# First-layer attention scores: masked full-array matmuls against two heads side by side in 32-row tiles

## The chip, the cores and the metric

The kernel runs on all 8 cores of one Trainium2 chip, as one program without traffic between the cores: cores 0 to 3 take the first batch entry, cores 4 to 7 the second, and each computes 256 of its 1024 query rows. The metric is the device time of the slowest core in microseconds (us).

## The reference

Shapes: x is 2 x 1024 x 128 (batch, tokens, width), all in fp32. The output is x plus two branches of the normalized tokens xn.

```python
x = L0_attn_x
xn = _layernorm(x, axis=-1)
x = x + _L0_attn_ref(xn, ...) + _L0_ffn_ref(xn, ...)

# first branch: 16 heads of 8 columns, rotary positions, softmax over all keys
q = q * cos + rotate_half(q) * sin
k = k * cos + rotate_half(k) * sin
scores = jnp.einsum('bhqd,bhkd->bhqk', q, k) / np.sqrt(HD)
attn = jax.nn.softmax(scores, axis=-1)
out = jnp.einsum('bhqk,bhkd->bhqd', attn, v)

# second branch: 8 heads of 128 columns, 8 experts a head, two chosen for values and two for outputs
gate = (one_hot(top2) * vals[..., None]).sum(-2)
v = jnp.einsum('bshep,bshe->bhsp', xv, gate_v)
att = jax.nn.softmax(jnp.einsum('bhqp,bhkp->bhqk', q, k) * SCALE, axis=-1)
```

The text calls the first branch the first layer and the second branch the second layer, as the kernel's own names do.

## The kernel before, in words

**Stages.** A front (0 to about 39 us) normalizes the tokens, projects them, rotates queries and keys, and splits each rotated value into a high and a low part in fp32r. Then come the maxima of the first layer's scores, then 32 "beats" of the first layer with other work beside them, then eight steps of the second layer.

**The head slots.** The 16 heads are in NG = 4 groups of GH = 4. Within a group, each head owns 32 partitions (SLOT) of a turned tile: row 0 of a slot is for the maximum (the keys hold -1 there), rows 1 to 24 are the high and low parts. `k_t` is [128, group, 1024 keys]. `q_t` is [128, group, head, 256 queries]: for each head a copy of the queries in which the rows of the other three heads are zero, so that one full-array matmul of 128 rows gives one head's scores. The copies are made by multiplying `q_turned` with `head_mask`: group 0 on VectorE (L1059), groups 1 to 3 on GpSimd (`spread`, L378).

**The maxima.** For each group, query tile and head an item ("X", g, t, j) makes two matmuls of 512 keys (`key_maxima`, L776) into a pair of PSUM banks, which VectorE reduces to one column of `max_pad` (L1119); 8 items a group, 32 in all, two pairs of banks in turn. Ten items come before the first beat (between them key turns "K", query forms "F" and projections "Q" of the second layer), the other 22 stand one to a beat in b0 to b21. When a group's eight are done, `turn_rows` (L783) transposes `max_pad`, and ScalarE's `put_rows` (L572) copies one row for each head into `q_t`, four activations of 1x256. Through the -1 in the keys the maximum is then subtracted from the scores.

**A beat** b is (group b // 8, key tile b % 8). TensorE: four matmuls of 128 keys x 256 queries (L927), two for each bank; then the items beside this beat; then `head_products` of the beat before (L912), four 128x32 matmuls from `prob` into four partition ranges of the bank `pv`. ScalarE: two exponentials of 128x512 (L622) into one of the PROBS = 4 slots of `prob`; then `move_output` at the end of a group (L598), the items beside the beat, at b % 8 = 6 `put_rows` of the next group. The scores, the rows and the items K, F, Q, A and T use three single banks in turn.

**What stands beside the beats** is written out in `first_layer_fillers` (L65): X in b0 to b21; K and Q in b5, b8, b11, b14; ("B", g), the turning back of a group's output, in b10, b18, b26; the experts' values of the second layer's first head from b17: "A" (three matmuls of 512, weighed on ScalarE, L586) in b17, b19 and every second beat after, "V" (six matmuls, weighed on VectorE), "M" (maxima of the second layer) and "T" from b20. VectorE's gate arithmetic (`gate_part`, 13 parts) is spread over b0 to b13; its end (L1110) frees GpSimd's three multiplications of the gates (L415 to L417), and the first weighing waits for them (`sparse_made`).

Each engine runs its own list in order and waits by semaphores: `d_filled`/`d_freed` for the pairs of banks, `st_filled`/`st_freed` for the single ones. The item in n-th place may be filled when the item three places (single) or two places (pairs) before it is freed.

## Time and profile before

| what | value |
|---|---|
| median of 3 runs | 309.03 us (308.95 to 309.73) |
| profiled execution, slowest core (core 6) | span 307.6 us |
| spans of the eight cores | 302.5 to 307.6 us |
| median of the runs less the span of the profiled execution | 1.4 us |
| busy share: TensorE matmuls, VectorE, GpSimd, ScalarE | 88%, 80%, 56%, 52% |

The profile gives the span from the first to the last instruction of the profiled execution and no time of its own around it; the fourth line of the table sets it against the timed runs. PE is TensorE's matmuls, PEld its weight loads, DVE is VectorE, ACT ScalarE, POOL GpSimd. "L912" is line 912 of the kernel. A matmul's duration in the trace includes its way through the array, so matmuls that follow each other overlap in it; the time one costs is read from one start to the next.

### The profile page before, as it was taken

The numbers are of one execution on the slowest core, as the hardware profiler recorded it, in microseconds if no ns is written. First come the engines' busy times: TensorE is split into PE (matmuls) and PEld (weight loads), VectorE is DVE, ScalarE is ACT, GpSimd is POOL, SyncE is SP. The second block draws the span as 40 slices with busy tenths as digits, with TensorE's granted clock in tenths as the row PEclk, the third lists the DMA queues.
The fourth block names the chain that finished last, engine by engine and source line by source line (L and its number), as shares of the span: only waits on it lengthen the run. The fifth ranks groups of instructions, "written<-read, shape, count | busy, mean of one in ns | idle before, by whom it ended". The sixth has DMA issues, their size and how long they took to land.

```text
span 307.6 us, 4511 instructions; the slowest of 8 cores (302.5 to 307.6 us)
## 1 busy us (share of the span) xinstructions
PE 271.6 (88%) x1508; PEld 208.8 (68%) x1508; DVE 247.0 (80%) x619; ACT 158.8 (52%) x390; POOL 172.1 (56%) x115
## 2 busy tenths in 40 slices
PE   6459299899999899999989989989989989999953
PEld 5449277565656556788778778778768868788932
DVE  4859959799976464677898898898898898888885
ACT  1024257588796967464653653643643643553500
POOL 8437804603080085079848849849849849558910
PEclk9796859799999999999999999999999999999987
DMA  6830000001000010221021021021011002001000
GB/s 125 149 85 3 0 0 0 2 1 64 6 2 0 0 70 1 67 73 68 1 70 68 0 71 69 0 70 68 0 69 70 0 0 71 1 0 70 0 0 17
DMA packets 7638, 11.03 MB, mean 36 GB/s; under 512 B 2752, under 2 KB 5440, under 8 KB 7616
## 3 DMA queue, kind: packets, MB, share of 16 engines
q1 hardware_dynamic: 7616, 10.75, 12.0%
q8 instruction: 12, 0.20, 0.3%
q14 instruction: 10, 0.08, 0.1%
HBM read 10.62 MB, written 0.13 MB: 35 GB/s over the span
## 4 chain that ended last, share of the span: by engine, by line
PE 66%; DVE 23%; SPq 3%; DMA 3%; ACT 3%; issue 2%; DVEq 0%
PE psum L761 12%; PE psum L763 11%; PE psum L762 11%; PE psum L864 8%; PE psum L927 6%; PE psum L912 6%; PE psum L776 5%; DVE go L1182 3%; DVE v_f L1144 3%; DMA wo_s<-in_wo_t 3%; DVE acc L1144 3%; DVE ctx_lo L1199 2%; DVE m_pad L1171 2%; ACT q_t L572 2%; PE psum L825 2%
## 5 line engine op out<-in xcount | busy, mean ns | idle before, releaser
L586 ACT ACTIVATE prod<-psum,gates 128x128 f32<-128x128 f32 x192 | 54.9, 372 | 54.4 <-PE psum L763 54.4
L1144 DVE SCALAR_TENSOR_TENSOR v_f<-psum,gates,v_f 128x128 f32<-128x128 f32 x256 | 69.5, 342 | 6.5 <-PE psum L763 6.5
L761 PE MATMUL psum<-wv_hi,x_hi 128*128 128x512 f32 x128 | 56.7, 443 | 3.1 <-DVE den L1178 2.1
L763 PE MATMUL psum<-wv_lo,x_hi 128*128 128x512 f32 x128 | 50.4, 394 | 0.0
L762 PE MATMUL psum<-wv_hi,x_lo 128*128 128x512 f32 x128 | 50.3, 393 | 0.0
L1119 DVE TENSOR_REDUCE max_pad<-psum 128x1 f32<-128x1024 f32 x32 | 38.6, 1217 | 9.8 <-PE psum L776 9.4
L622 ACT ACTIVATE prob<-psum 128x512 f32<-128x512 f32 x64 | 34.6, 597 | 15.3 <-PE psum L927 15.0
L393 POOL TENSOR_TENSOR wv_lo<-raw_v,wv_hi 128x1024 fp32r<-128x1024 f32 x8 | 19.4, 2428 | 38.9 <-ACT wv_hi L552 29.6
L1142 DVE TENSOR_SCALAR v_f<-psum,gates 128x128 f32<-128x128 f32 x64 | 19.5, 346 | 24.2 <-PE psum L763 24.0
L1144 DVE SCALAR_TENSOR_TENSOR acc<-psum,go,acc 128x128 f32<-128x128 f32 x128 | 34.5, 342 | 2.4 <-PE psum L763 2.3
L423 POOL TENSOR_TENSOR part<-prod 128x768 f32<-128x768 f32 x16 | 29.5, 1842 | 11.8 <-ACT prod L586 11.8
L440 POOL TENSOR_TENSOR p_sum<-prob 128x1024 f32<-128x1024 f32 x7 | 16.7, 2392 | 30.1 <-ACT prob L644 24.2
L864 PE MATMUL psum<-prob,v_f 128*128 128x256 f32 x128 | 32.5, 378 | 0.0
L761 PEld LDWEIGHTS psum<-wv_hi,x_hi 128*128 128x128 f32 x128 | 24.1, 188 | 11.1 <-DVE den L1178 4.7
L644 ACT ACTIVATE prob<-psum 128x512 f32<-128x512 f32 x32 | 19.2, 605 | 22.0 <-PE psum L763 21.9
L927 PEld LDWEIGHTS psum<-q_t,k_t 128*128 128x128 f32 x128 | 18.0, 193 | 14.8 <-ACT prob L622 5.9
L763 PEld LDWEIGHTS psum<-wv_lo,x_hi 128*128 128x128 f32 x128 | 24.0, 188 | 5.7
L927 PE MATMUL psum<-q_t,k_t 128*128 128x256 f32 x128 | 25.0, 313 | 2.0 <-ACT q_t L572 1.8
L762 PEld LDWEIGHTS psum<-wv_hi,x_lo 128*128 128x128 f32 x128 | 24.1, 189 | 3.8
L864 PEld LDWEIGHTS psum<-prob,v_f 128*128 128x128 f32 x128 | 23.6, 189 | 3.8
L776 PE MATMUL psum<-k_t,q_t 128*128 128x512 f32 x64 | 23.5, 452 | 1.0 <-ACT k_t L515 0.7
L1171 DVE TENSOR_REDUCE m_pad<-psum 128x1 f32<-128x1024 f32 x16 | 19.5, 1218 | 2.2 <-PE psum L825 2.0
(149 smaller groups left out, 527.1 us busy)
## 6 DMA issues: line engine op xcount, KB each, us to landing
raw_v<-in_wv SPq DMA_DIRECT2D x8, 512.0 KB, 3.3
raw_o<-in_wo SPq DMA_DIRECT2D x8, 512.0 KB, 3.2
wqk_s<-in_wqk SPq DMA_DIRECT2D x1, 1024.0 KB, 12.6
x_all<-in_x SPq DMA_DIRECT2D x2, 256.0 KB, 3.3
w_in_s<-in_w_in SPq DMA_DIRECT2D x1, 256.0 KB, 6.1
b_in_s<-in_b_in SPq DMA_DIRECT2D x1, 192.0 KB, 6.2
out<-acc SPq DMA_DIRECT2D x1, 128.0 KB, 1.8
bo_s<-in_bo SPq DMA_DIRECT2D x1, 64.0 KB, 8.7
```

The costliest lines, as they stand in the source:

```text
L423: ins = pool.tensor_tensor(part2[:, :, :, :], prod[:, ts, 0:2, :], prod[:, ts, 2:4, :], ALU.add)
L586: ins = act.activation(prod[:, t, e, :], bank[:, e * P:(e + 1) * P], ACT.Copy, scale=gates[:, col:col + 1])
L622: act.activation(prob[:, b % PROBS, k * HALF:(k + 1) * HALF], drain(("beat", b, k)), ACT.Exp, scale=SCALE1).then_inc(st_freed, 1)
L761: pe.matmul(bank, l_hi, r_hi, start=True, stop=False)
L762: pe.matmul(bank, l_lo, r_hi, start=False, stop=False)
L763: return pe.matmul(bank, l_hi, r_lo, start=False, stop=True)
L776: ins = pe.matmul(bank[:, cols], q_t[:, g, j, t * P:(t + 1) * P], k_t[:, g, cols], start=True, stop=True)
L864: ins = pe.matmul(pv[:, 0:QS], v_f[s % 2][:, t, :], prob[:, (2 * s + k // 2) % PROBS, at:at + QS], start=t == 0, stop=t == NT - 1)
L927: ins = pe.matmul(bank[:, c * QS:(c + 1) * QS], k_t[:, g, t * P:(t + 1) * P], q_t[:, g, 2 * k + c, :], start=True, stop=True)
L1119: ins = dve.tensor_reduce(max_pad[:, g, t, j, 0:1], d_at(n), AX_X, ALU.max)
L1144: ins = dve.scalar_tensor_tensor(out=outs[side], in0=src, scalar=g, in1=outs[side], op0=ALU.mult, op1=ALU.add)
L1171: dve.tensor_reduce(m_pad[:, t, 0:1], d_at(n), AX_X, ALU.max).then_inc(d_freed, 1)
```

## The change

- **Tiles of 32 rows.** `q_t` becomes [128, group, 256] without copies and masks; `head_mask`, `max_pad`, both kinds of spreading and their semaphores go. A head's matmul takes the 32 partitions of its slot from `k_t` and `q_t`.
- **Maxima.** An item is now ("X", g, t, pair, k): two heads by 512 keys, one matmul for each head, in the two banks of a pair. The reduce gives two columns of `half_max`; after a group's eight items one VectorE operation takes the larger of the two key halves and writes it into column 0 of each slot of `qs`, the queries in token layout. `turn_rows` turns `qs` again, and `put_rows` is one activation of 128x256.
- **Scores.** Two beats share two key tiles: beat b makes heads 0 and 1 (b even) or 2 and 3 (b odd) for both tiles, in the order tile 0 of both heads, tile 1 of both heads; each head has its own bank.
- **Products.** `head_products` comes every second beat, with 16 matmuls for two beats.

```diff
-    maxima = [("X", g, t, j) for g in range(NG) for t in range(NQ) for j in range(GH)]
+    maxima = [("X", g, t, pair, k) for g in range(NG) for t in range(NQ) for pair in range(GH // 2) for k in range(2)]
...
-        pool.memset(max_pad[:, :, :, :, :], 0.0).then_inc(blanks_made, 1)
...
-            pool.tensor_tensor(q_t[:, g, :, :], queries, own, ALU.mult).then_inc(q_spread_pool, 1)
...
-            bank = drain(("rows", g))
-            for j in range(GH):
-                ins = act.activation(q_t[j * SLOT:j * SLOT + 1, g, j, :], bank[j * SLOT:j * SLOT + 1, 0:QS], ACT.Copy)
...
+            act.activation(q_t[:, g, :], drain(("rows", g))[:, 0:QS], ACT.Copy).then_inc(st_freed, 1)
...
-            wait(act, prob_used, b - PROBS + 1)
+            wait(act, prob_used, b // 2 - 1)
...
-            bank = room(D_AT["X", g, t, j])
-            for k in range(2):
-                cols = slice(k * HALF, (k + 1) * HALF)
-                ins = pe.matmul(bank[:, cols], q_t[:, g, j, t * P:(t + 1) * P], k_t[:, g, cols], start=True, stop=True)
+            bank = room(D_AT["X", g, t, pair, k])
+            for c in range(2):
+                rows = slice((2 * pair + c) * SLOT, (2 * pair + c + 1) * SLOT)
+                ins = pe.matmul(bank[:, c * HALF:(c + 1) * HALF], q_t[rows, g, t * P:(t + 1) * P],
+                                k_t[rows, g, k * HALF:(k + 1) * HALF], start=True, stop=True)
             ins.then_inc(d_filled, 1)
 
         def turn_rows(g):
-            pe.wait_ge(d_freed, D_AT["X", g, NQ - 1, GH - 1] + 1)
+            pe.wait_ge(max_put, g + 1)
...
+        def head_products(n):
+            g, pair = n // (NT // 2), n % (NT // 2)
+            if pair == 0:
                 pe.wait_ge(o_t_made, g) if g else pe.wait_ge(v_stack_made, 1)
+            pe.wait_ge(st_freed, ST_AT["beat", n, GH - 1] + 1)
+            for c in range(2):
+                t = 2 * pair + c
+                for j in range(GH):
+                    at = (j % 2 * 2 + c) * QS
+                    ins = pe.matmul(pv[j * SLOT:(j + 1) * SLOT, 0:QS], v_st[:, t, g * GH + j, :],
+                                    prob[:, (2 * n + j // 2) % PROBS, at:at + QS], start=t == 0, stop=t == NT - 1)
             ins.then_inc(prob_used, 1)
+
+        def head_scores(b):
+
+            n, g = b // 2, b // NT
+            heads = [b % 2 * 2, b % 2 * 2 + 1]
+            banks = [fill(("beat", n, j)) for j in heads]
+            for c in range(2):
+                t = b % NT // 2 * 2 + c
+                for j, bank in zip(heads, banks):
+                    rows = slice(j * SLOT, (j + 1) * SLOT)
+                    ins = pe.matmul(bank[:, c * QS:(c + 1) * QS], k_t[rows, g, t * P:(t + 1) * P], q_t[rows, g, :],
+                                    start=True, stop=True)
+                    if c:
+                        ins.then_inc(st_filled, 1)
...
-            for k in range(2):
-                bank = fill(("beat", b, k))
-                for c in range(2):
-                    ins = pe.matmul(bank[:, c * QS:(c + 1) * QS], k_t[:, g, t * P:(t + 1) * P], q_t[:, g, 2 * k + c, :],
-                                    start=True, stop=True)
-                ins.then_inc(st_filled, 1)
+            head_scores(b)
             for item in BESIDE[b]:
                 work[item[0]](*item[1:])
-            if b:
-                head_products(b - 1)
+            if b % 2 and b > 1:
+                head_products(b // 2 - 1)
...
-        for j in range(GH):
-            dve.tensor_scalar(q_t[:, 0, j, :], q_turned[:, 0, :], head_mask[:, j:j + 1], None, ALU.mult).then_inc(q_spread, 1)
...
-            ins = dve.tensor_reduce(max_pad[:, g, t, j, 0:1], d_at(n), AX_X, ALU.max)
-            ins.then_inc(d_freed, 1)
+            dve.tensor_reduce(half_max[:, g, k, t, 2 * pair:2 * pair + 2], d_at(n).rearrange("p (j k) -> p j k", j=2), AX_X,
+                              ALU.max).then_inc(d_freed, 1)
+            if (t, pair, k) == (NQ - 1, GH // 2 - 1, 1):
+
+                dve.wait_ge(d_freed, n + 1)
+                halves = [half_max[:, g, i, :, :].rearrange("p t (j a) -> p t j a", a=1) for i in range(2)]
+                dve.tensor_tensor(qs[:, :, g * GH:(g + 1) * GH, 0:1], halves[0], halves[1], ALU.max).then_inc(max_put, 1)
```

## Rows read from the trace of the kernel before

**Rows 1.** The page's forty slices of the span, busy tenths; PEclk is the granted clock.

```profile
PE   6459299899999899999989989989989989999953
...
DVE  4859959799976464677898898898898898888885
...
PEclk9796859799999999999999999999999999999987
```

**Rows 2.** Windows: length, busy PE, PEld, DVE, ACT, POOL (x instructions), TensorE's clock, DMA.

```profile
35.40:45.60 10.20, 8.61 (x33) 7.07 (x33) 7.05 (x9) 4.50 (x7) 1.77 (x1) 0.50 0.00 0
...
52.50:55.90 3.40, 1.70 (x9) 1.33 (x10) 2.29 (x3) 2.70 (x7) 3.34 (x3) 1.00 0.00 0
55.90:59.30 3.40, 3.40 (x17) 1.74 (x16) 2.62 (x3) 1.96 (x4) 2.81 (x2) 0.50 0.02 5
59.30:85.00 25.70, 25.43 (x206) 15.06 (x202) 25.32 (x34) 20.05 (x39) 2.39 (x1) 1.00 0.07 21
85.00:108.00 23.00, 21.84 (x157) 13.35 (x154) 13.61 (x22) 18.90 (x47) 6.53 (x4) 1.00 0.00 1
108.00:127.00 19.00, 18.98 (x144) 11.66 (x137) 10.30 (x36) 11.37 (x27) 10.06 (x7) 1.00 0.08 29
```

**Rows 3.** Timeline ahead of b0: start, duration, engine, line, xcount, [idle before].

```profile
46.35 8.44 DVE L1119 TENSOR_REDUCE max_pad<-psum 128x1 f32<-128x1024 f32 x7 [0.86 <-PE psum L776]
...
53.15 0.38 PE L783 MATMUL psum<-ident,max_pad 128*128 128x128 f32 x2
53.56 1.54 ACT L572 ACTIVATE q_t<-psum 1x256 fp32r<-1x256 f32 x4
55.15 0.74 PE L927 MATMUL psum<-q_t,k_t 128*128 128x256 f32 x4 [1.62 <-ACT q_t L572]
56.68 1.22 DVE L1119 TENSOR_REDUCE max_pad<-psum 128x1 f32<-128x1024 f32 x1 [1.90 <-PE psum L776]
```

**Rows 4.** Groups of VectorE from 56.6 to 86.4: count, busy and mean ns, idle before.

```profile
L1119 DVE TENSOR_REDUCE max_pad<-psum 128x1 f32<-128x1024 f32 x15 | 18.2, 1211 | 2.2 <-PE psum L776 2.1
...
L1127 DVE RECIPROCAL rden<-psum 128x8 f32<-128x8 f32 x1 | 0.2, 201 | 0.0
```

**Rows 5.** Timeline of one beat on TensorE, then L912's durations (ns, min/median/max).

```profile
60.42 0.16 PEld L912 LDWEIGHTS psum<-prob,v_st 128*32 128x32 f32 x8 [0.36 <-ACT prob L622]
60.43 0.64 PE L912 MATMUL psum<-prob,v_st 128*32 128x256 f32 x8
...
60.99 0.54 PEld L927 LDWEIGHTS psum<-q_t,k_t 128*128 128x128 f32 x4 [0.41 <-ACT prob L622]
...
61.46 0.30 PEld L776 LDWEIGHTS psum<-k_t,q_t 128*128 128x128 f32 x2
...
62.13 0.16 PEld L912 LDWEIGHTS psum<-prob,v_st 128*32 128x32 f32 x8 [0.37 <-ACT prob L622]
...
L912 PE MATMUL psum<-prob,v_st x20: 379/403/403, 60.4 to 63.9; 128*32 128x256 f32 x20
```

**Rows 6.** Timeline: the gates on GpSimd, the first weighing on ScalarE, b19's scores.

```profile
85.28 1.31 POOL L415 TENSOR_TENSOR oh<-oh,top 128x640 f32<-128x640 f32 x1 [10.91 <-DVE top L1110]
...
88.04 1.56 POOL L417 TENSOR_TENSOR gates<-oh 128x640 f32<-128x640 f32 x1
...
91.26 1.14 ACT L586 ACTIVATE prod<-psum,gates 128x128 f32<-128x128 f32 x4 [0.24 <-PE psum L763]
...
93.64 0.53 PEld L927 LDWEIGHTS psum<-q_t,k_t 128*128 128x128 f32 x4 [0.41 <-ACT prob L622]
```

**Rows 7.** Timeline ahead of b24: what TensorE waits for, then b24's scores.

```profile
105.54 0.19 PEld L761 LDWEIGHTS psum<-wv_hi,x_hi 128*128 128x128 f32 x1 [1.27 <-ACT q_t L572]
...
108.38 0.53 PEld L927 LDWEIGHTS psum<-q_t,k_t 128*128 128x128 f32 x4 [0.41 <-issue]
```

**Rows 8.** Groups of ScalarE from 88 to 127.4: exponentials, and copies of 128x256.

```profile
L622 ACT ACTIVATE prob<-psum 128x512 f32<-128x512 f32 x33 | 17.9, 599 | 9.1 <-PE psum L927 8.8
...
L598 ACT ACTIVATE o_t<-psum 128x256 f32<-128x256 f32 x2 | 0.8, 384 | 0.3 <-PE psum L912 0.2
```

More of the change, by code:

```diff
@@ L48 @@
 BEATS = NG * NT
+DOUBLE_BEATS = BEATS // 2
 LEAD = 2
@@ L140, in number_fills @@
     for b in range(BEATS):
-        for k in range(2):
-            st["beat", b, k] = len(st)
+        for j in range(b % 2 * 2, b % 2 * 2 + 2):
+            st["beat", b // 2, j] = len(st)
         for item in BESIDE[b]:
@@ L210, in build @@
     ks = sb(front, "ks", [P, NT, NH1, SLOT])
-    qs = sb(front, "qs", [P, NQ, NH1, SLOT])
-    q_turned = sb(front, "q_turned", [P, NG, QS])
+    q_cos, q_sin = sb(front, "q_cos", [P, QS]), sb(front, "q_sin", [P, QS])
     w_in_s = sb(front, "w_in_s", [P, W_IN])
@@ L240, in build @@
     k_t = sb(first, "k_t", [P, NG, S], F32R)
-    q_t = sb(first, "q_t", [P, NG, GH, QS], F32R)
+    q_t = sb(first, "q_t", [P, NG, QS], F32R)
     v_st = sb(first, "v_st", [P, NT, NH1, SLOT])
@@ L341, in _ @@
         pool.memset(v_st[:, :, :, HD1:HD1 + 1], 1.0)
-        pool.memset(m_pad[:, :, :], 0.0)
-        pool.memset(max_pad[:, :, :, :, :], 0.0).then_inc(blanks_made, 1)
+        pool.memset(m_pad[:, :, :], 0.0).then_inc(blanks_made, 1)
         def table(tab, ts):
@@ L371, in _ @@
                            ALU.add).then_inc(v_stack_made, 1)
-        def spread(g):
-            shape = [P, GH, QS]
-            queries = q_turned[:, g, :].rearrange("p (a n) -> p a n", a=1).broadcast_to(shape)
-            own = head_mask[:, :].rearrange("p (j a) -> p j a", a=1).broadcast_to(shape)
-            pool.tensor_tensor(q_t[:, g, :, :], queries, own, ALU.mult).then_inc(q_spread_pool, 1)
-        pool.wait_ge(st_freed, ST_AT["queries"] + 1)
-        for g in range(1, NG):
-            spread(g)
         pool.wait_ge(x_hi_made, 1)
@@ L528, in _ @@
         round_keys(0)
-        act.activation(q_turned[:, :, :].rearrange("p g n -> p (g n)"), drain("queries"), ACT.Copy).then_inc(st_freed, 1)
+        act.activation(q_t[:, :, :].rearrange("p g n -> p (g n)"), drain("queries"), ACT.Copy).then_inc(st_freed, 1)
         round_keys(1)
@@ L618, in _ @@
         for b in range(BEATS):
-            wait(act, prob_used, b - PROBS + 1)
+            wait(act, prob_used, b // 2 - 1)
             for k in range(2):
-                act.activation(prob[:, b % PROBS, k * HALF:(k + 1) * HALF], drain(("beat", b, k)), ACT.Exp,
+                act.activation(prob[:, b % PROBS, k * HALF:(k + 1) * HALF], drain(("beat", b // 2, b % 2 * 2 + k)), ACT.Exp,
                                scale=SCALE1).then_inc(st_freed, 1)
@@ L763, in product, with key_maxima @@
             return pe.matmul(bank, l_hi, r_lo, start=False, stop=True)
[L765 to L769 removed]
+        def key_maxima(g, t, pair, k):
+            if (t, pair, k) == (0, 0, 0):
                 pe.wait_ge(st_freed, ST_AT["K", g, 1] + 1)
[L771 to L776 removed]
+            bank = room(D_AT["X", g, t, pair, k])
[3 more added lines that the diff above has]
+                                k_t[rows, g, k * HALF:(k + 1) * HALF], start=True, stop=True)
             ins.then_inc(d_filled, 1)
         def turn_rows(g):
[L780 removed]
+            pe.wait_ge(max_put, g + 1)
             bank = fill(("rows", g))
             for t in range(NQ):
[L783 removed]
+                ins = pe.transpose(bank[:, t * P:(t + 1) * P], qs[:, t, g * GH:(g + 1) * GH, :].rearrange("p j r -> p (j r)"),
+                                   ident[:, :])
             ins.then_inc(st_filled, 1)
@@ L1013, in _ @@
         q4 = heads(queries)
-        qa, qb = heads(q_turned[:, 0, :].rearrange("p (t n) -> p t n", n=P)), heads(q_turned[:, 1, :].rearrange("p (t n) -> p t n", n=P))
+        qa, qb = heads(q_cos[:, :].rearrange("p (t n) -> p t n", n=P)), heads(q_sin[:, :].rearrange("p (t n) -> p t n", n=P))
         own = slice(0, NQ)
@@ L1054, in _ @@
             split_keys(c)
-        dve.wait_ge(mask_made, 1)
-        dve.wait_ge(st_freed, ST_AT["queries"] + 1)
-        for j in range(GH):
-            dve.tensor_scalar(q_t[:, 0, j, :], q_turned[:, 0, :], head_mask[:, j:j + 1], None, ALU.mult).then_inc(q_spread, 1)
         def cube(a):
```

42 lines of the change are left out of this document (11 added, 31 removed).

## The prediction

> **What bounds the kernel now.** I read the strip of forty slices first [rows 1]. The reader is to see three regions: up to slice 7 no engine is full and TensorE's clock changes between its two levels; slices 8 to 11 show TensorE and VectorE both at 9; from slice 12 on TensorE stays at 8 or 9 and VectorE falls back at first. The first layer's 32 beats (b0 to b31) lie between 55 and 127 us, so I cut that stretch into windows [rows 2]. In 59.3:85.0 (b2 to b14) VectorE is busy 25.32 of 25.70 us and TensorE 25.43: both are full. In 85:108 (b15 to b23) VectorE falls to 13.61 of 23.00, TensorE has 21.84, ScalarE 18.90. In 108:127 TensorE has 18.98 of 19.00 and no other engine more than 11.37. Everything after 127 us is the second layer, which the change does not touch: time won before it is handed on whole, and only that time counts.
>
> Then the timelines. Before b0 stands a bare chain [rows 3]: VectorE's maxima to 54.79, the transposes at 53.15, four one-row activations from 53.56 for 1.54 us (L572), b0's scores at 55.15, and VectorE's next maximum at 56.68 after 1.90 us of idleness. From there VectorE works without a gap until 86.3 us: 15 maxima of 1211 ns, and the gate arithmetic fills the rest [rows 4]. One beat takes TensorE 1.71 us, read between the first weight loads of one line [rows 5]: products 60.42 to 60.99 (0.57), scores to 61.46 (0.47), maxima to 62.13 (0.67), which makes 1.71. So b2 to b14 are paced by VectorE (1.87 us a beat), with TensorE just behind; b24 to b31 by TensorE alone.
>
> **What the change does, part by part.**
>
> *Masks and spreads.* Three GpSimd multiplies, four VectorE multiplies, the mask and one memset go. GpSimd is idle afterwards, waiting for ScalarE; VectorE's multiplies end before the keys are ready. Zero. The first maxima (39.6 to 52.4 us) run partly at half clock (0.50 in 35.4:45.6, [rows 2]), where a pair side by side streams in half the time, but each now stands between full-array transposes and pays two changes of array shape. I take zero; bounds from the rest of the bare chain: 1 us won, 2 us lost if the clock rises later.
>
> *put_rows.* Four activations of 1.54 us become one of 128x256, which takes 384 ns in the o_t group [rows 8]: 1.15 us less each. Ahead of b0 it is all on the path. Ahead of b24 it is too: ScalarE's four activations hold TensorE for 1.27 us until 105.54 [rows 7]. Ahead of b8 and b16 VectorE hides it.
>
> *The added maximum.* Once per group VectorE waits for its own last reduce and takes a maximum of 8 columns, priced by the 128x8 reciprocal, 0.20 us [rows 4]. The first falls in the bare chain but beside the two lead items; groups 1 and 2 fall into VectorE's full stretch: 0.4 us lost. Behind that wait on VectorE are the next gate part and maximum; TensorE's turn_rows waits for it, with b7's scores behind it. From there to the next maximum being ready is about 1.6 us, against 1.86 us of work VectorE still holds. Zero, and 0.6 us each if the clock is low.
>
> *TensorE's work.* Column counts stay; what changes is how many matmuls run together, and weight loads between them. The best row for a tiled array is the products' own: eight matmuls of 128x32 span 0.64 us and the single one lasts 379 to 403 ns, so the second round of four starts 0.24 us after the first [rows 5], although 256 full-array columns take 0.115 (scores: 0.47 for four). After the second round it is 0.33 us (0.57 minus 0.24) until the next shape's weights load. So a tiled round costs 0.24 us, a last one 0.33, entering a shape some 0.11. Scores become two rounds (0.48 against 0.47: nothing); a maximum of 512 columns becomes one round, 0.24 plus 0.11 for the longer stream = 0.35, against 0.56 (the maxima's 0.67 less 0.11 for the change into columns); products for two beats in one go are 3 x 0.24 + 0.33 = 1.05 against 1.14. Two plain beats cost 2 x (0.48 + 0.35) + 1.05 = 2.71 and 0.11 for the entry = 2.8 against 3.42. The other end: rows that overlap fully, loads included, give 0.12 a round of scores and 0.23 a maximum, about 2.0 for two beats. In 108:127 every beat has a full-array filler between scores and products, and there two beats cost 2 x (0.24 + 0.33) + 0.11 + 0.11 + 1.05 = 2.41 against 2.28 now: 0.5 us lost over eight beats, or 1.4 won at the other end. I take 0.1 lost. The Trainium skill, TensorE: Matmul & The Clock Gate, Part 3, says that matmuls of different row groups start about 4 ns apart and that a weight load passes a running matmul only where the row group differs. The 0.24 us rounds agree with the second half; by the first alone the optimistic end would hold.
>
> **The sum, along the path.**
> 1. b0 1.15 us earlier; scores, maximum and hand-over after it take about 1.15 us instead of 1.53 (56.68 minus 55.15), so VectorE starts some 1.5 us earlier. Less 0.4 for the two added maxima: the gates' arithmetic ends 1.1 us earlier. TensorE at 1.4 us a beat no longer matters in b2 to b14, which remain at VectorE's 1.87: the 0.3 us a beat won there is worth nothing.
> 2. GpSimd's three gate multiplies (85.28 to 89.60) then end at 88.5, and the first weighing of experts on ScalarE, now 91.26, starts there [rows 6]: this dependence is what is late next. TensorE reaches b18 early and then waits: b19's scores need that weighing's bank and then b18's first exponential [rows 8], 88.5 + 1.14 + 0.6 = 90.3 with the hand-over, against 93.64 now: 3.3 us won.
> 3. b19 to b24 take 14.74 us now (93.64 to 108.38). Minus 1.27 of stall, plus 0.25 (three maxima at -0.2, two entries and the wider product groups at the prices above): 13.7, so b24 starts at 104.0, 4.4 us earlier. ScalarE's own load in 85:108 is 18.90 less 2.3 for rows in 23 [rows 2], so it is close but not the bound.
> 4. b24 to b31: 0.1 lost. 4.3 us.
> 5. The clock. In 52.50:55.90 TensorE was busy 1.70 of 3.40 us, and the next window had 0.50 of the clock; at 55.9:59.3 fully busy at 0.50, it came back to 1.00 [rows 2]. With less streaming in b0 to b18 and a wait before b19, such drops become likely. While VectorE paces they cost nothing; I charge 0.8 us for one at b19.
> Net 3.5 us: 307.6 becomes 304.1 of span. The span lies 1.4 us under the median of 309.03, and I leave that distance: 305.5.
>
> **Rivals.**
> A. *Row tiles overlap fully.* For it: the two heads use different rows and banks. Against: the products' second round. b19 to b24 then lose another 5 x 0.24 + 3 x 0.12 = 1.6, b24 to b31 1.5 more, and the hand-overs before b0 some 0.3: 302.0.
> B. *The half clock comes to the streams themselves.* Mechanism: with half the rows working and TensorE waiting for VectorE, the clock goes to 1.2 GHz in b0 to b18 and has not returned when the expert products of b19 to b23 start; each us streamed there takes two. About 11 us of b15 to b23 is streaming; if half of it is slow, 5.5 us more: 311.0. It decides as soon as over 4.3 us of streaming is slow. For it: the drop at 55.9 after a half-idle stretch. Against: two full-array streams a beat from b19. The Trainium skill (same page, Part 1) says the clock is halved by default and released by activity; by that rule alone a less active array risks this, and the drop at 55.9 agrees.
> C. *Changes of shape eat it.* Where I count 0.11 an entry and 0.09 more for an exit, a full pipeline drain of 0.22 each (0.33 less 0.11) would apply: in b15 to b31 two row-to-full changes and one back per two beats are new, so 8.5 x 3 x 0.1 to 0.2 = 2.5 to 5, on average 3: 308.4, no change. The Trainium skill, TensorEngine Tiling (Array Packing), Key Properties, says changing the tiling mode drains the engine; the gaps round the products agree (0.11 in, 0.33 from round to load).
> D. *The change does less than it says*: pairs run one after the other, each behind its own load at 0.24 us. Scores then cost 0.96 a beat instead of 0.48; over the 13 beats from b19 that is 6.2 us, more than the 4.3 won: 311 or more. The products' four that start together speak against it.
>
> **Chances.** Forecast 0.52, A 0.20, C 0.13, B 0.10, D 0.05. A measurement of this kernel tells 0.3%, 0.9 us, from no change. Faster (under 308.1): forecast, A, and 0.05 of C = 0.77. Slower (over 310.0): B and D = 0.15. Same: the rest of C, 0.08. Range: from A with the front's 1 us to the upper side of C, 301.0 to 309.8; B and D are left out.
>
> **What would show it.** Right: b0's scores about 1.1 us after the transposes instead of 2.0; VectorE still full until some 85 us; the first weighing right behind GpSimd's gates near 88.5; b19 near 90, b24 near 104, the second layer behind the last beat as long as now (about 180 us). Scores' second pair 0.24 us after the first says forecast, 0.12 says A. Clock under 1.00 in windows between 89 and 120 says B; gaps over 0.3 us between scores and fillers say C. I am wrong if VectorE is idle between b2 and b14, if b24 to b31 take over 20 us, or if the first maxima end later than 52.4.

## The result and the profile after

The changed kernel takes 320.25 us (median of 4 runs, 319.62 to 321.79) against 309.31 beside it (4 runs): a ratio of 1.0368, 95% interval 1.0335 to 1.0401. It is slower by 3.7%; the forecast was 305.5 us and faster. In some executions of any kernel the cores of one die show a lower clock and the time is longer; times of experiments below are medians of the runs without that (here 320.63 us), and so are the ratios. The spans of the eight cores now run from 307.4 (core 1) to 318.8 us (core 2); before they lay within 5.1 us.

The strip of the slowest core, to be laid over [rows 1]:

```profile
PE   7667998897878888899989989989989989999954
...
DVE  5769547974983743367699798798798798788985
...
PEclk9697655555696897999999999999999999999977
```

Counted from 0, PE has lost its nines between slices 9 and 16, DVE falls to 3 and 4 in four of the slices 12 to 16, and the granted clock stays at 5 in slices 5 to 9. The windows of [rows 2], the same stretches and 45.60:52.50:

```profile
35.40:45.60 10.20, 10.20 (x35) 6.79 (x34) 5.24 (x5) 2.86 (x7) 0.00 (x0) 0.50 0.00 0
45.60:52.50 6.90, 6.90 (x22) 3.83 (x22) 3.99 (x4) 4.92 (x8) 4.82 (x3) 0.50 0.00 0
...
59.30:85.00 25.70, 22.75 (x151) 11.35 (x148) 19.38 (x25) 14.46 (x27) 2.36 (x1) 0.50 0.07 22
85.00:108.00 23.00, 18.73 (x151) 10.57 (x147) 14.71 (x24) 14.27 (x32) 6.47 (x4) 0.85 0.00 1
108.00:127.00 19.00, 15.44 (x109) 9.07 (x111) 9.30 (x26) 11.80 (x31) 6.13 (x4) 0.91 0.08 28
```

In 59.3:85.0, where VectorE was to stay full, it works 19.38 us instead of 25.32, and TensorE has the clock at 0.50 instead of 1.00. Two things are to be seen in them. First, the half clock: it is granted from 34 to 85 us without a break on this core, and it holds while the profile shows TensorE busy all the time (10.20 of 10.20 and 6.90 of 6.90). That busy time includes each matmul's way through the array: of the 0.72 us from the pair of maxima at 45.41 to the next matmul at 46.13, the columns take 0.43, the spacing that 512 columns have at the half clock in `rates` below. Second, idle time where the clock is back: in 108:127 TensorE works 15.44 of 19.00 us at 0.91, before 18.98.

How much of 30 to 130 us each core spends at 1.2 GHz, and its span: 27.3 us and 307.4, 37.5 and 310.5, 37.6 and 310.3, 37.6 and 311.2, 47.8 and 314.5, 47.8 and 315.2, 54.6 and 317.7, 61.4 and 318.8; before 9.6 to 13.7 us on every core. All cores run the same program, and the more half clock a core has, the later it ends; I read the 11.4 us between the ends as the clock's.

The scores' starts, read from L908, against the steps of the prediction:

| | forecast | core 2 | core 0 |
|---|---|---|---|
| b0 | 54.0 | 54.0 | 53.2 |
| first weighing (L568) | 88.5 | 97.8 | 93.4 |
| b19 | 90.3 | 99.6 | 95.2 |
| b19 to b24 | 13.7 | 16.7 | 14.0 |
| b24 to b31 | 15.6 | 18.1 | 16.7 |
| b31 to the end | 184.5 | 184.5 | 184.5 |
| span | 304.1 | 318.8 | 310.5 |

The miss in the span of core 2 is 318.8 less 304.1 = 14.7 us: 9.3 of it are there at b19, 3.0 come up to b24 and the rest up to b31, so all of it lies between b0 and b31.

The timeline of core 0 around b17 and b18 shows the idle time. Here the clock is full:

```profile
88.45 1.54 POOL L403 TENSOR_TENSOR gates<-oh 128x640 f32<-128x640 f32 x1
...
91.00 1.07 PE L895 MATMUL psum<-prob,v_st 128*32 128x256 f32 x16
92.13 0.38 ACT L580 ACTIVATE o_t<-psum 128x256 f32<-128x256 f32 x1 [2.35 <-PE psum L895]
92.42 1.08 ACT L604 ACTIVATE prob<-psum 128x512 f32<-128x512 f32 x2
93.37 1.16 ACT L568 ACTIVATE prod<-psum,gates 128x128 f32<-128x128 f32 x4
93.61 0.33 PEld L908 LDWEIGHTS psum<-q_t,k_t 32*128 32x128 f32 x4 [2.02 <-ACT prob L604]
```

The products of b14 and b15 are the last thing in b17 (91.00). ScalarE's copy of the group's output (`move_output`, L580) stands in ScalarE's list behind b16's exponentials, ahead of b17's, and has waited 2.35 us for them. Behind it queue b17's exponentials (92.42) and the first weighing (93.37), and behind the exponentials b18's scores, for which TensorE idles 2.02 us. The gates had been done since 90.0. It repeats at b8 and b24: on this core the waits of ScalarE for L895 are 3 and add up to 6.4 us.

```profile
ACT prob L604 <- PE psum L908: 17.7, 26, 2.0
...
ACT o_t L580 <- PE psum L895: 6.4, 3, 2.4
```

In the kernel before, on its core 0, the same wait (L598 for L912) is one of 0.2 us.

One thing went better than forecast. Timeline of VectorE ahead of the key turns, before and then after:

```profile
25.55 0.68 DVE L1032 TENSOR_TENSOR tok<-xn,turn_b 128x512 f32<-128x512 f32 x1
...
30.85 2.27 DVE L1032 TENSOR_TENSOR tok<-xn,turn_b 128x512 f32<-128x512 f32 x1
33.04 4.68 DVE L1039 TENSOR_TENSOR ks<-tok,ks 128x512 fp32r<-128x512 f32 x2
```

```profile
30.22 0.69 DVE L1022 TENSOR_TENSOR tok<-xn,turn_b 128x512 f32<-128x512 f32 x1
30.83 0.69 DVE L1029 TENSOR_TENSOR ks<-tok,ks 128x512 fp32r<-128x512 f32 x1
31.69 0.69 DVE L1029 TENSOR_TENSOR ks<-tok,ks 128x512 fp32r<-128x512 f32 x1 [0.17 <-ACT ks L497]
34.52 1.23 DVE L1101 TENSOR_REDUCE half_max<-psum 128x2 f32<-128x1024 f32 x1 [2.13 <-PE psum L754]
```

The same three operations took 2.3 us each before, and the trace of before has both sizes itself: L1032 takes 0.68 us for the first half of the keys and 2.27 for the second, which runs beside this on GpSimd:

```profile
30.67 6.50 POOL L378 TENSOR_TENSOR q_t<-q_turned,head_mask 128x1024 fp32r<-128x1024 f32 x3
```

Each of VectorE's lasted as long as one of GpSimd's (6.50 / 3 = 2.2). The change removes the spreads; the keys are split by 32.4 instead of 37.7, and the first maximum is reduced at 34.52 instead of 40.92. But the maxima that follow stand at the half clock and lose what was won, so that b0 starts at 54.0 on core 2: the forecast's own number, by luck, since two effects that it did not have cancel.

The Trainium skill, SBUF — State Buffer, Who interferes with whom, states that a VectorE instruction with two SBUF inputs contends with a GpSimd instruction that reads SBUF, and that one in a two-port mode contends with GpSimd too, where the loser is held for the whole instruction. The 2.3 us against 0.69 here agree with the first. The masks further down (6.05 us against 1.13) agree with the second, though no trace shows which mode they ran in.

### The profile page after: what moved, and what is told of

Its sections match the earlier page's. It is cut to its first block, busy times and chain, and to the rows that moved or that the text cites. A ratio compares the mean times of both kernels' runs of the same rounds, so it can differ in the third digit from the quotient of the medians.

```text
span 318.8 us, 4518 instructions; the slowest of 8 cores (307.4 to 318.8 us)
## 1 busy us (share of the span) xinstructions
PE 279.7 (88%) x1508; PEld 207.9 (65%) x1508; DVE 241.2 (76%) x618; ACT 154.5 (48%) x378; POOL 164.3 (52%) x111
## 4 chain that ended last, share of the span: by engine, by line
PE 67%; DVE 20%; ACT 4%; DMA 3%; SPq 3%; issue 2%; DVEq 0%; ACTq 0%
PE psum L743 13%; PE psum L745 11%; PE psum L744 11%; PE psum L844 8%; PE psum L895 7%; PE psum L908 5%; PE psum L754 4%; DVE v_f L1131 3%; ACT prob L604 3%; DVE go L1169 3%; DMA wo_s<-in_wo_t 3%; PE psum L727 2%; DVE ctx_lo L1186 2%; PE psum L697 2%; DVE m_pad L1158 2%
## 5 line engine op out<-in xcount | busy, mean ns | idle before, releaser
L568 ACT ACTIVATE prod<-psum,gates 128x128 f32<-128x128 f32 x192 | 54.9, 372 | 53.7 <-PE psum L745 53.6
L743 PE MATMUL psum<-wv_hi,x_hi 128*128 128x512 f32 x128 | 58.8, 459 | 1.7 <-DVE den L1165 1.7
L1101 DVE TENSOR_REDUCE half_max<-psum 128x2 f32<-128x1024 f32 x32 | 38.9, 1220 | 17.8 <-PE psum L754 17.8
L745 PE MATMUL psum<-wv_lo,x_hi 128*128 128x512 f32 x128 | 51.2, 400 | 0.0
L744 PE MATMUL psum<-wv_hi,x_lo 128*128 128x512 f32 x128 | 51.1, 399 | 0.0
L379 POOL TENSOR_TENSOR wv_lo<-raw_v,wv_hi 128x1024 fp32r<-128x1024 f32 x8 | 19.4, 2425 | 45.5 <-ACT wv_hi L538 35.4
L426 POOL TENSOR_TENSOR p_sum<-prob 128x1024 f32<-128x1024 f32 x7 | 16.7, 2390 | 30.1 <-ACT prob L626 24.3
L908 PE MATMUL psum<-q_t,k_t 32*128 32x256 f32 x128 | 20.5, 403 | 12.7 <-ACT prob L604 11.1
L908 PEld LDWEIGHTS psum<-q_t,k_t 32*128 32x128 f32 x128 | 13.1, 242 | 26.8 <-ACT prob L604 19.5
L895 PE MATMUL psum<-prob,v_st 128*32 128x256 f32 x256 | 22.3, 479 | 0.0
L754 PE MATMUL psum<-k_t,q_t 32*128 32x512 f32 x64 | 21.6, 679 | 0.7 <-ACT k_t L501 0.7
```

Of the source, the lines that this page charges most:

```text
L568: ins = act.activation(prod[:, t, e, :], bank[:, e * P:(e + 1) * P], ACT.Copy, scale=gates[:, col:col + 1])
L743: pe.matmul(bank, l_hi, r_hi, start=True, stop=False)
L744: pe.matmul(bank, l_lo, r_hi, start=False, stop=False)
L745: return pe.matmul(bank, l_hi, r_lo, start=False, stop=True)
L754: ins = pe.matmul(bank[:, c * HALF:(c + 1) * HALF], q_t[rows, g, t * P:(t + 1) * P], k_t[rows, g, k * HALF:(k + 1) * HALF], start=True, st ...
L895: ins = pe.matmul(pv[j * SLOT:(j + 1) * SLOT, 0:QS], v_st[:, t, g * GH + j, :], prob[:, (2 * n + j // 2) % PROBS, at:at + QS], start=t == ...
```

## The experiments

Theory when they were made: two costs, the late products and a half clock that the 32-row streams bring on. Rivals: changes of array shape, the tiles' own rates, and banks awaited in pairs. Ratios are to the kernel before, run beside each.

**The tiles by themselves.** `rates` leaves the whole computation out and streams matmuls without any wait on other engines: stretches of full-array matmuls, and between them 32-row matmuls of one, two and four slots, of 256 columns, column tiles, and an alternation.

```diff
+        full(60)
+        rows(60, 1)
+        full(60)
+        rows(60, 2)
...
```

> This kernel leaves the whole computation out: on all eight cores TensorE runs streams of matmuls from loaded data without waits, and the output is a copy of PSUM. Stages, each behind 60 full-array matmuls of 512 columns: 60 single 32-row matmuls; 60 pairs in two row groups; 60 fours in four row groups (all 512 columns); 80 pairs of 256; 60 fours of 128x32 column tiles of 256; then 20 changes between one full-array matmul and a pair, and 20 changes between two fours of column tiles and a pair. Theory clock (32-row tiles count for less activity, so that TensorE falls to 1.2 GHz although it is never idle): the granted clock stays 1.00 in the full-array stretches and falls to 0.50 inside the stages with one or two row groups. Rival (only idleness of TensorE counts, the kernel's waits brought the clock down): 1.00 in every stage. On the costs of a tile: if weights are loaded beside another group's matmul, a pair of 256 columns starts every 0.12 us; if not, every 0.24 us. A change of shape costs 0.1 to 0.2 us by the products' rows of the kernel before.

Windows of core 0: one slot at a time (30 to 42), two side by side (60 to 72), four (88 to 100), the alternation of a full-array matmul with a pair (182 to 196):

```profile
30.00:42.00 12.00, 12.00 (x30) 9.12 (x29) 0.00 (x0) 0.00 (x0) 0.50 0.00 0
60.00:72.00 12.00, 12.00 (x105) 10.41 (x106) 0.00 (x0) 0.00 (x0) 1.00 0.00 1
88.00:100.00 12.00, 12.00 (x216) 10.54 (x218) 0.00 (x0) 0.00 (x0) 1.00 0.01 1
...
182.00:196.00 14.00, 14.00 (x32) 5.50 (x30) 0.00 (x0) 0.00 (x0) 0.51 0.00 0
```

With one slot at work the clock is 0.50 on all eight cores, with two or four 1.00 on all eight, and in the full-array stretch ahead (10 to 20 us) 1.00 on all eight too; in the alternation it is 0.51 to 1.00, by core. The one-slot stream has no hidden pauses: before the clock fell, its 512 columns started every 0.227 us, as full-array matmuls do, and at the half clock every 0.427. So the theory holds for one slot and not for two, which it had also named; the rival, 1.00 in every stage, is out. At full clock a pair of 512 columns starts every 0.228 us, as a full-array matmul does (0.229), and a pair of 256 every 0.12: the slots overlap wholly, the lower end of what was expected. The alternation on core 3, at full clock:

```profile
178.71 0.19 PEld L204 LDWEIGHTS psum<-xr 128*128 128x128 f32 x1 [0.25 <-issue]
178.72 0.49 PE L204 MATMUL psum<-xr 128*128 128x512 f32 x1
179.14 0.18 PEld L211 LDWEIGHTS psum<-xr 32*128 32x128 f32 x2 [0.24 <-issue]
179.14 0.50 PE L211 MATMUL psum<-xr 32*128 32x512 f32 x2
```

Starts lie 0.43 us apart instead of 0.23: each change of shape costs 0.20 us. So both the gain of pairs and the price of changing are real, and the half clock can come without idleness. But the changed kernel works with pairs, and a stream of pairs keeps 1.00: this run shows that thin work can lower the clock, not that it is what lowered it in the kernel.

**The two suspects, alone and together.** `early_products` gives the products of two beats in the first beat in which they can run, at the end of the beat after; `full_rows` lets scores and maxima use all 128 rows (without masks, so its scores are sums over four heads); `early_full` does both; `warm_maxima` adds two full-array matmuls ahead of each pair of maxima. The first hunk is `early_products`, the second `full_rows` (the same in scores and maxima).

```diff
-            if b % 2 and b > 1:
+            if b % 2 == 0 and b:
...
-                rows = slice((2 * pair + c) * SLOT, (2 * pair + c + 1) * SLOT)
+                rows = slice(0, P)
```

> One line is changed from the kernel after: the products of beats 2n and 2n+1 are issued in beat 2n+2 instead of 2n+3. Theory late products (ScalarE's move_output of a group stands behind products that come a beat later than before, so exponentials and then TensorE wait, 2.02 us each at b18 and b26 of the kernel after): three group ends lose about 2 us each, some also in clock, so the time falls by 4 to 7 us to 313 to 316 us, and the waits of 2 us before the scores of b10, b18 and b26 are gone. Theory clock alone: the time moves by less than 1 us.

> The kernel after with the 32-row tiles taken back to 128 rows in scores and maxima: order, banks, products and put_rows stay. The queries are not masked, so every head's scores become the sum over its group's four heads and the output is not the reference's; the instruction counts and sizes are those of the kernel after. Theory clock: the clock is that of the kernel before, and with only late products left, the time is 312 to 315 us. Theory shapes (changes between row tiles, column tiles and the full array cost more than the pairs give back): also faster, but with the clock of the kernel after in 35:52. Rival (waits alone, late products and both banks awaited at once): no change, 318 to 321 us.

> Both edits on the kernel after: products one beat earlier, and 128 rows instead of 32 in scores and maxima (unmasked queries, so every head's scores are the sum over four heads and the output is not the reference's). Each alone gave 310.1 us against 320.3. If late products and the thin row tiles (by way of the clock) are separate costs, the two add up: 300 to 303 us. If they are one cost seen twice (late products make TensorE idle, idleness lowers the clock), 307 to 310 us.

> Added to the kernel after: ahead of the two 32-row matmuls of each maxima item, two full-array matmuls of 512 columns into the same banks, whose results are overwritten; nothing else changes. Theory clock (the change thinned TensorE's activity, and 34 to 85 us run at 1.2 GHz on the slow cores): with the streaming of the kernel before put back, the clock is back at 1.00 by 46 us and for most of b0 to b23, and the time falls to 311 to 315 us although work was added. Rival (TensorE's work and waits, the clock is a side effect): 32 x 0.46 us of added streaming is paid where TensorE paces, 320 to 328 us.

| | us | ratio, interval |
|---|---|---|
| `early_products` | 310.13 | 1.0029, 1.0006 to 1.0053 |
| `full_rows` | 310.13 | 1.0028, 1.0003 to 1.0053 |
| `early_full` | 301.36 | 0.9739, 0.9726 to 0.9752 |
| `warm_maxima` | 327.63 | 1.059, 1.0537 to 1.0642 |

Each edit gives back 3.4% (1.0368 less 1.0029 or 1.0028), both give 6.3%: the two costs nearly add, and together they are more than the loss. `early_products` and `full_rows` both brought more than expected. `full_rows` cleans the clock (half clock for 3 to 10 us between 30 and 130 us on each core, after: 27 to 61) and keeps the waits at the groups' ends (ScalarE's wait of L580 on core 0: 7.1 us in three). The windows of `early_full`, its slowest core:

```profile
35.40:45.60 10.20, 9.87 (x57) 8.24 (x55) 9.38 (x9) 7.07 (x13) 1.90 (x1) 0.91 0.00 0
59.30:85.00 25.70, 23.97 (x194) 15.28 (x193) 23.54 (x33) 18.26 (x38) 8.91 (x5) 1.00 0.07 21
```

Its b0 starts at 45.8 on core 0, 7.4 us ahead of the same core after: that is about what the half clock cost in the front. The changed kernel itself bears it out: its core 1, the only one with the clock at 1.00 from 29 to 46 us, starts b0 at 46.5, the other seven at 52.8 to 54.0. And one core of `early_products` (core 4) had only 20.5 us of half clock: its span is 298.5, as short as those of `early_full` (297.5 to 299.5), with every change of array shape still in it. So of the two things that `full_rows` takes away, the clock is the one that costs. What lowers the clock is less clear. Two heads' matmuls side by side have half the rows at work, and they also take half the time of two full-array ones; `full_rows` undoes both at once, so thin rows and shorter streams stand as rivals, and no run parts them. In `warm_maxima` the theory missed (311 to 315 us) and the rival's 320 to 328 holds: the clock rose (1.00 in 35.4:45.6 and 0.76 in 59.3:85.0 on its slowest core) with every row tile still in place, and the added streams cost more than it gave.

**The late products, from both sides.** `late_move` leaves the products late and moves only ScalarE's copy of a group's output one beat back; `before_pairs_late` puts the late pairs into the kernel before. The hunk is that of `late_move`.

```diff
-            if b % NT == 0 and b:
+            if b % NT == 1 and b > 1:
                 move_output(b // NT - 1)
```

> The kernel after with ScalarE's move_output at the end of a group issued one beat later (behind the exponentials of b9, b17, b25 instead of b8, b16, b24); the products stay where they are. Theory late products by way of move_output: the waits of 2 us before the scores of b10, b18 and b26 vanish and the time falls to 310 to 314 us, most of what issuing the products earlier gave. Rival (late products hurt by holding the slots of prob or by their place on TensorE): less than 2 us.

> The kernel before with products for two beats in one group of 16 and issued in the odd beat 2n+3, as in the kernel after; matmuls full-array and masked, spreads where they were. It puts late products alone on the kernel before. Theory late products: three group ends of about 2 us each are lost, less what the paired products save (about 1 us by before_spread_pairs against before_spread): 312 to 316 us. Rival (late products hurt only together with the low clock): 308 to 310 us.

`late_move` takes 310.6 us (1.0022, 0.9986 to 1.0057): moving three copies of 0.38 us wins 10 us, as much as issuing the products earlier, which shows that the damage of the late products is done through this wait. ScalarE's waits on core 0, in the changed kernel 6.4 us, are in `late_move`:

```profile
ACT o_t L580 <- PE psum L895: 2.2, 3, 1.0
```

The waits themselves shrink by 4.2 us; the half clock shrinks too, to 20 to 44 us a core from 27 to 61, so part of the 10 us comes by way of the clock, and how much was not parted. `before_pairs_late` takes 312.73 us (1.0094, 1.0062 to 1.0127), within its expectation, and its waits of the copy are as long (6.5 us in three on core 0). So late pairs hurt there too, but by 0.9%, or some 1.3% against early pairs, which win 0.4% in the kernels below, not 3.4. In the changed kernel TensorE waits for both banks before a beat's first scores; in the kernel before the first two need one bank. The half clock is another candidate: it lasts 10 to 17 us a core there, 27 to 61 in the changed kernel. That either makes the difference is argued; it was not tried.

**The front.** `before_spread` only delays GpSimd's spreads in the kernel before until the keys are split; `before_spread_pairs` adds paired products, issued early. `front_full` is `early_products` with masked full-array maxima for group 0; `early_keep` is `early_products` with 28 and 4 full-array warming matmuls between the key turns instead of 12 and 2. The hunk is that of `before_spread`.

```diff
         pool.wait_ge(st_freed, ST_AT["queries"] + 1)
+        pool.wait_ge(k_lo_made, 2)
```

> The kernel before with one wait added: GpSimd's three spreads of the queries start only when VectorE has split the keys. Theory contention (in the kernel before, VectorE's key sum and key splits took 2.27 and 2.3 us while GpSimd worked on the spreads, in the kernel after 0.69 us without them): sum and splits take 0.7 us, the first keys are turned 4 us earlier, and the time falls by 2 to 5 us to 304 to 307 us. Rival (the long operations have another cause, or the spreads come too late for group 1): no change or slower, 309 to 312 us.

> The kernel before_spread (spreads behind the key splits, masked full-array matmuls, four-row put_rows) with products for two beats in one group of 16 matmuls, issued without delay in the even beat after. By the trace two groups of eight cost 1.14 us and one of 16 costs 1.05, plus one entry of 0.11 less; with half the changes of array shape 0.2 us per two beats where TensorE paces (b15 to b31): 1 to 2 us faster than before_spread. Rival (the group comes in one lump between scores and delays exponentials): equal or up to 2 us slower.

> The kernel after with two edits: products issued one beat earlier, and the maxima of group 0 (the eight before the first beat) with masked queries and 128 rows again, the masks multiplied on VectorE between the key split and the first maximum; groups 1 to 3 and all scores keep 32-row tiles. Theory clock at the front (in early_products the cores whose clock was at 1.00 from 29 to 46 us had b0 at 46 us and a span of 298.5, the others b0 at 52 to 55 and 302 to 307): the maxima before b0 run at 1.00 on nearly all cores, b0 starts at 46 to 48 us on all, 301 to 304 us. Rival (the beats' own row tiles cost the rest of the clock and the time between 60 and 100 us): 305 to 309 us.

> The kernel early_products with more of the transposes that keep TensorE busy while it waits for the keys: 28 instead of 12 before the first key turn, 4 instead of 2 before the second. Theory clock at the front: TensorE enters the maxima at 1.00 on more cores, b0 moves from 52 to 55 us towards 47, 302 to 307 us. Rival (the row-tiled maxima lower the clock by themselves): no change, 308 to 311 us.

| | us | ratio, interval |
|---|---|---|
| `before_spread` | 308.04 | 0.996, 0.9944 to 0.9976 |
| `before_spread_pairs` | 307.47 | 0.9922, 0.9903 to 0.9941 |
| `front_full` | 306.16 | 0.9869, 0.9826 to 0.9913 |
| `early_keep` | 308.4 | 0.9949, 0.992 to 0.9978 |

`before_spread` fell short of its theory (304 to 307), and paired products added 0.6 us where 1 to 2 were expected. In both kernels the collision only moved: VectorE's four masks now ran beside the spreads and took 6.08 us on the core read in each, against 1.13 before. In the other two the rivals' ranges hold (305 to 309, 308 to 311). Their b0 starts at 45.6 to 48.2 us (`front_full`) and 43.0 to 49.0 (`early_keep`), where `early_products` has it between 45.4 and 55.3. The latest b0 comes 7 and 6 us earlier, yet only 4 and 2 us of that reach the end: `front_full` still has the clock at 0.61 in 48:96 on its slowest core. So the half clock does not come from the front alone; it also comes in the beats.

**What tiled scores are worth.** `maxima_full` is `early_products` with masked full-array maxima in all groups, so that of the change's row tiles only the scores remain. In `maxima_full_apart` GpSimd's masks wait for VectorE's; `maxima_full_keep` adds the 28 and 4 warming matmuls. `before_apart_pairs` is the kernel before with the same front and paired, early products, and without any row tile; `before_apart_pairs_12` takes its warming back to 12 and 2, `before_apart_keep` its pairing. The hunks are those of `before_apart_pairs`, the waits that count the products following suit.

```diff
         pool.wait_ge(st_freed, ST_AT["queries"] + 1)
+        pool.wait_ge(q_spread, GH)
...
-            keep_warm(12 if k == 0 else 2)
+            keep_warm(28 if k == 0 else 4)
...
-            if b:
-                head_products(b - 1)
+            if b % 2 == 0 and b:
+                head_products(b // 2 - 1)
```

> As front_full, but the maxima of all four groups use masked queries and 128 rows (GpSimd makes the masks of groups 1 to 3 behind the key splits); only the scores are in 32-row tiles. Theory clock in the beats: with the maxima's streaming back, the clock is 1.00 from about 37 to 290 us on all cores as in early_full, and the time is that of early_full, 300 to 303 us. Rival (row-tiled scores among full-array work cost their changes of shape, 0.2 us each by the stream measurement, twice a beat): 303 to 306 us.

> The kernel after, with products one beat earlier and the maxima as masked full-array matmuls, so that only the scores and products run in tiles; here GpSimd's multiplications for groups 1 to 3 start only after VectorE's four for group 0. If the two engines slow each other there (four masks took 6.05 us side by side), the masks are back near 1.1 us each, b0 starts near 47 to 48 us instead of 52.2, and the gap between 306.6 and the 301.4 us of the unmasked version is mostly this: 302 to 304 us. Rival: the gap is the tiled scores themselves (half clock in b0 to b8, changes of shape); then b0 comes earlier but the time stays at 305 to 307.

> The same with the warming matmuls before the key turns raised from 12 and 2 to 28 and 4. If TensorE's clock in the bare front still costs something there, 0.5 to 1.5 us less than without them; if the masks were all of it, no difference, or up to 1 us more for the added streams.

> The kernel before with full-array scores and maxima, GpSimd's spreads after VectorE's masks, products paired and issued early, and 28 and 4 warming matmuls. If the front's contention and clock carry what is left, 303 to 306 us, under the 307.5 of the version without the wait for the masks; within 1 us of the version with tiled scores if the tiles by themselves are worth nothing; 2 us or more above it if a tiled score or the single activation for the rows is worth something.

> The kernel before with GpSimd's spreads behind VectorE's masks and paired early products, warming matmuls left at 12 and 2. The version with 28 and 4 took 301.45. If the spreads' place carries the 6 us between 307.5 and 301.5, this one stands at 302 to 303; if the clock between key turns and first maxima carries them, at 305 to 307, with half clock after 30 us in the records.

> The kernel before with GpSimd's spreads behind VectorE's masks and 28 and 4 warming matmuls, products beat by beat as before. If paired products are worth the 0.4% that they brought beside the other placing of the spreads, 302.5 to 303; if nothing once the front is short, 301.5.

| | us | ratio, interval |
|---|---|---|
| `maxima_full` | 306.59 | 0.9903, 0.9868 to 0.9937 |
| `maxima_full_apart` | 308.69 | 0.9992, 0.9965 to 1.0019 |
| `maxima_full_keep` | 307.55, all six runs (300.33 to 308.78) | none: runs too scattered |
| `before_apart_pairs` | 301.45 | 0.9735, 0.9713 to 0.9756 |
| `before_apart_pairs_12` | 302.2 | 0.9768, 0.9752 to 0.9784 |
| `before_apart_keep` | 302.49 | 0.9779, 0.976 to 0.9799 |

`maxima_full` came above both of its ranges, 300 to 303 and 303 to 306. The masks, VectorE's timeline in `maxima_full` (core 0) and then in `maxima_full_apart` (core 0):

```profile
33.56 6.05 DVE L1070 TENSOR_SCALAR q_m<-q_t,head_mask 128x256 fp32r<-128x256 f32 x4
```

```profile
31.73 1.13 DVE L1070 TENSOR_SCALAR q_m<-q_t,head_mask 128x256 fp32r<-128x256 f32 x4
```

The two engines are apart, b0 starts at 45.2 to 48.9 us where `maxima_full` had 46.6 to 52.2, and the time is 2 us worse, against the first theory's 302 to 304 and above the rival's 305 to 307 as well. The rival's mechanism, that the gap is the tiled scores, fits better: the half clock grew, from 3 to 14 us a core in `maxima_full` to 10 to 31. Why it grew when the masks were moved is not shown. Between 30 and 130 us, half clock and span core by core in `maxima_full_apart`: 9.5 us and 297.4, 10.3 and 299.4, 20.4 and 303.9, 20.4 and 304.4, 23.9 and 304.6, 27.2 and 308.0, 30.7 and 307.8, 30.7 and 308.5. In `before_apart_pairs_12`, the same front, warming and pairing without tiles, it is 0 to 10.2 us and 297.5 to 300.9. That pair of kernels prices the tiled scores with what belongs to them (the order of the scores, both banks awaited, one activation for the rows): 308.69 against 302.2, 2.2% by the ratios. Window 59.3:85.0 of the slowest core, in `maxima_full_apart` and then in `before_apart_pairs`:

```profile
59.30:85.00 25.70, 25.70 (x134) 13.55 (x134) 18.41 (x25) 12.46 (x25) 2.36 (x1) 0.58 0.06 21
```

```profile
59.30:85.00 25.70, 23.72 (x192) 15.45 (x190) 23.20 (x31) 19.61 (x43) 8.91 (x5) 1.00 0.07 21
```

The first is busy without a pause at 0.58 of the clock; the second has pauses and 1.00. On core 6, where `maxima_full_apart` and `before_apart_pairs_12` both have 9.5 us of half clock, they end at 297.4 and 297.5. More cores say a little more for the tiles. Over the kept runs, the cores whose mean clock is 0.965 to 0.976 have a mean span of 297.0 us in `maxima_full_apart` (16 cores) and of 298.6 in `before_apart_pairs_12` (30). So at the same clock the tiled kernel is 1 to 2 us shorter; what it loses, it loses on the cores whose clock falls, and the slowest core sets the time. The one run of `maxima_full_keep` in which no core's mean clock is under 0.96 took 300.33 us, the other five 305.8 to 308.8.

Best is `before_apart_pairs`, without row tiles and computing all of the reference: 301.45 us, 2.65% below the kernel before and better than its expected 303 to 306. `before_apart_pairs_12` and `before_apart_keep` came within their first theories. The wait of GpSimd behind VectorE's masks stands in all three `before_apart` kernels; taking the warming away costs 0.3%, taking the pairing away 0.4%, so by subtraction the wait carries the rest, some 2%. It was not run alone.

## Why the prediction was wrong

Two terms of the sum failed. The place of the product groups was priced at nothing, and undoing it gives back 3.4%, some 10 us. The clock was charged 0.8 us, and undoing what lowered it gives back 3.4% too. A third term, "Zero" for masks and spreads, hid two effects that cancelled. The steps one by one:

- **Masks and spreads, "Zero" and the bare front.** Wrong twice, with opposite signs. GpSimd's spreads were not hidden: VectorE's key arithmetic took 4.9 us longer beside them (2.27 + 4.68 against 3 x 0.69) and the key turns came later by it. And the maxima in pairs did not profit from it: they ran at the half clock to b0, at a price of 7.4 us (core 0, 53.2 against 45.8). I had named the clock here as 2 us at most.
- **put_rows.** Right. After, one activation takes 0.38 us at 53.54, and b0's scores start 1.17 us behind the transposes (52.81 to 53.98) where they started 2.00 behind.
- **VectorE as the pace of b2 to b14 (step 1).** It fell: 19.38 of 25.70 us busy. At half clock a beat takes TensorE longer than the 1.87 us of VectorE: b0 to b12 took 31.0 us on core 2 against 24.0 in the kernel before.
- **The gates and the first weighing (step 2).** The dependence was named rightly and was not what came last. The first weighing followed the gates by 3.4 us on core 0, behind ScalarE's copy and b17's exponentials.
- **TensorE's work, products.** A step that failed, with the clock the costliest: the product groups were priced as matmuls (1.05 against 1.14 us) and their place was left out. A pair that is issued a beat later is a moved step, and `move_output` waits for it at each group's end. Undoing it is worth 3.4%, moving only the copy 3.5%.
- **The clock (step 5).** The other step that failed. It was charged 0.8 us; `full_rows`, which keeps it up, is 10.5 us below the changed kernel. "While VectorE paces they cost nothing" took VectorE's pace for granted, though TensorE stood just behind it. Rival B had the mechanism, thinner work and streams at 1.2 GHz, but charged it only from b19 on, at 311.0; it was there from 34 us. Whether its "less active array" or the shorter streams lowered the clock stays open: `rates` has a stream without a pause at half clock when one slot works, but pairs, which the kernel uses, kept 1.00 there.
- **The size of a tiled round.** Forecast 0.24 us from the products' row. In the kernel the second pair of scores starts mostly 0.19 to 0.22 us after the first at the full clock (0.35 to 0.38 at the half); streamed alone, pairs of 256 columns follow each other at 0.12. Rival A's rate is possible, then, but not in the scores' order here; the cause was not tried (there two rounds in turn share their banks, in the stream they don't).
- **Rivals C and D.** A change of shape costs 0.20 us in the alternation, close to the 0.22 that C names and twice the 0.11 and 0.09 of the forecast. It is not what made the kernel slow: core 4 of `early_products`, with all the changes of shape, matches `early_full`. D is refuted: both heads' matmuls start together (b0's first scores on core 2 at 53.975 and 53.978 us).

What stays open: what in the tiled work lowers the clock in a kernel, thin rows or shorter streams (cores differ within one run: 9.5 to 30.7 us of half clock in `maxima_full_apart`), and why the late pairs cost 3.4% beside tiled scores and 0.9% beside full ones.

## What to carry to other kernels

Price a step that is moved by who waits for it on every engine, not by its own duration: the place of three copies of 0.38 us cost 10 us through the queue behind them and the clock. Before the array is filled less, ask what its clock does then: here the same work was 1 to 2 us shorter on cores that kept the clock, and the kernel 2.2% slower by the cores that did not. And look at operations whose duration differs between places in the trace of the kernel before (L1032: 0.68 against 2.27 us): keeping GpSimd apart from VectorE's masks was worth some 2% here, by subtraction, where the change lost 3.7.

## What was unexpected of the hardware

- A stream of matmuls on one 32-row slot runs at 0.50 of the clock on all 8 cores, though it had started a matmul every 0.227 us before the clock fell; two slots side by side have 1.00.
- Changing between full-array and 32-row matmuls of 512 columns costs 0.20 us each time; row pairs of 512 columns otherwise cost as much as one full-array matmul (0.228 against 0.229 us).
- VectorE beside GpSimd: `tensor_tensor` of 512 columns with two SBUF inputs 0.69 us alone and 2.3 beside a GpSimd multiply of 1024 columns; four `tensor_scalar` of 256 columns 1.13 us alone and 6.05 beside it. VectorE's and GpSimd's instructions end in turn.
